# A graph layer with a mixture of experts: shared tiles first, routing between them, and tile words of four items

## The edit

Routing and mixture become one stage. The shared expert's five tiles no longer gather: their rows are taken from the turned rows `xfT`, which are kept in the space of `x_rows` once those are written out. The weights of the shared expert are split into parts ahead of tile 0; choosing the experts and counting positions come around tile 0, slots and tables before tile 1, the scatters between the tiles of GpSimd, the merge of the slot lists after the hidden part of tile 3. The position counts use float16 operands. In the graph layers a word holds the node tiles of both ends of four items, and is read twice an octet, where two words of eight items were read at its start.

```diff
-    def node_tiles(pe, g):
-        words = [pe.value_load(tile_words[0:1, c, bass.ds(g, 1)], min_val=0, max_val=(T - 1) * (8 ** G - 1) // 7)
-                 for c in range(2)]
-        return [[((word >> (3 * u)) & 7).with_bounds(min_val=0, max_val=T - 1) for u in range(G)] for word in words]
+    def node_tiles(pe, q):
+        word = pe.value_load(tile_words[0:1, bass.ds(q, 1)], min_val=0, max_val=36 * (64 ** 4 - 1) // 63)
+        return [[((word >> (6 * u + 3 * side)) & 7).with_bounds(min_val=0, max_val=T - 1) for side in range(2)]
+                for u in range(4)]
...
                     def octet(g, again):
-                        tiles = node_tiles(pe, g)
                         for i in range(4):
+                            if i % 2 == 0:
+                                tiles = node_tiles(pe, g * 2 + i // 2)
                             sums(i, g * 4 + i, tiles, again or i >= 2)
...
             @block.sync
             def _(sp):
+                for lo, hi in APART:
+                    sp.dma_start(total_rows[0:N, :].rearrange("(t p) d -> p t d", p=P)[lo:hi],
+                                 x_rows[lo:hi]).then_inc(total_out, 16)
...
+                for c in EARLY:
+                    sp.dma_start(w1_in_rows[:, c, :], fc1_w[0, c * 128:(c + 1) * 128, :]).then_inc(w1_in[c], 16)
...
+                sp.wait_ge(xf_ok, T)
+                (token_rows <- xf)
+                for c in LATE:
+                    sp.wait_ge(w1_ok, c + 1 - RAW)
+                    sp.dma_start(w1_in_rows[:, c % RAW, :], fc1_w[0, c * 128:(c + 1) * 128, :]).then_inc(w1_in[c], 16)
+                sp.wait_ge(first_ok, 1)
+                (choice_token <- first, zeros; slot_token of the shared tiles <- shared_i; w2 of expert 0)
+                sp.wait_ge(tables_ok, 1)
+                for c in range(TOP):
+                    sp.wait_ge(scattered[c], 16 * T)
+                    (parts <- choice_token[c])
+                sp.wait_ge(merged, 1)
+                (slot_token of the routed tiles <- first_i, and wait)
                 groups = sp.value_load(last_group[0:1, 0:1], min_val=TOP, max_val=X)
-                sp.wait_ge(xg_in, 16)
                 load_w1(row_of(group_expert, 1, X - 1), 1)
...
             @block.gpsimd
                 tile(0, 0, False, False)
                 tile(1, 0, True, False)
-                with pool.Fori(2, end + 1) as j:
+                pool.wait_ge(choice_set, 16 * TOP)
+                pool.wait_ge(slots_ok, 1)
+                scatter_choices(range(0, 8))
+                tile(2, 1, True)
+                scatter_choices(range(8, TOP * T))
+                tile(3, 2, True)
+                tile(4, 3, True)
+                end = final_tile(pool)
+                with pool.Fori(SHARED, end + 1) as j:
                     tile(j, j - 1, True)
...
             @block.tensor
+                turn_rows()
+                scores()
-                turn_tokens(0, False)
                 first_product(0, 0, range(KD), False)
-                turn_tokens(1, True)
+                positions()
+                for j in range(1, SHARED):
+                    step(j, j > 1)
+                pe.wait_ge(tables_ok, 1)
+                end = final_tile(pe)
-                step(1, False)
-                with pe.Fori(2, end + 1) as j:
+                with pe.Fori(SHARED, end + 1) as j:
                     step(j, True)
...
             @block.scalar
+                act.wait_ge(x_var, 1)
+                nc.scalar.activation(x_std[:], x_mv[:, :, 1], ACT.Sqrt, bias=eps[0:P, :]).then_inc(x_std_ok, 1)
+                shared_parts(EARLY)
+                act.wait_ge(xf_ok, T)
+                act.wait_ge(total_out, 48)
+                for n in range(2 * T):
+                    (xfT <- bank[3 + n % 4], in the space of x_rows)
+                copy_tokens(0)                      # xgT_hi <- xfT for a shared tile
+                shared_parts(LATE)
+                act.wait_ge(exp_in, 1)
+                nc.scalar.activation(pr[:], pr[:], ACT.Exp).then_inc(exp_out, 1)
+                copy_tokens(1)
+                hidden(0)
+                act.wait_ge(shared_out, 16)
+                for j in range(1, SHARED):
+                    step(j, j > 1)
...
             @block.vector
+                rows_and_first()
+                shared_parts(EARLY)
+                token_parts(0, False)               # xgT_lo <- xfT - xgT_hi for a shared tile
+                shared_parts(LATE)
+                choose()
+                token_parts(1, True)
+                dve.wait_ge(x_turned_ok, 2 * T)
+                dve.wait_ge(token_out, 48)
+                hidden(0, False)
+                dve.wait_ge(w1_ok, KD)
+                slots_and_tables()
+                dve.wait_ge(choice_set, 16 * TOP)
+                for j in range(1, SHARED):
+                    step(j, j > 1)                  # merge() after the hidden part of tile 3
...
```

More of the change, by code:

```diff
@@ L108, in gnn_moe @@
         with moe:
-            mixture(nc, a, out, moe, sb, dram, bank, x_rows, ident, eps, before, ones, total_rows)
+            mixture(nc, a, out, moe, sb, dram, bank, x_space, x_rows, ident, eps, before, ones, total_rows)
 def row_stats(nc, chain, src, width, stats, mv):
@@ L512, in tile_word @@
                 def tile_word():
[L513 to L518, removed]
+                    link(nc.vector.scalar_tensor_tensor(out=item_tile[0:1, 0, :], in0=item_tile[0:1, 1, :], scalar=8.0,
+                                                        in1=item_tile[0:1, 0, :], op0=ALU.mult, op1=ALU.add))
+                    by_quad = item_tile[0:1, 0, :].rearrange("o (g u) -> o g u", u=4)
+                    link(nc.vector.tensor_copy(words_f[:], by_quad[:, :, 0]))
+                    for u in range(1, 4):
+                        link(nc.vector.scalar_tensor_tensor(out=words_f[:], in0=by_quad[:, :, u], scalar=float(64 ** u),
+                                                            in1=words_f[:], op0=ALU.mult, op1=ALU.add))
                     link(nc.vector.tensor_copy(tile_words[:], words_f[:]))
@@ L805, in sums @@
                                             psum[0:EB, to + lo:to + hi], pick[:, i, v, side * EB:(side + 1) * EB],
-                                            parts[side][half][:, bass.ds(tiles[side][2 * i + v], 1), lo:hi]
+                                            parts[side][half][:, bass.ds(tiles[2 * (i % 2) + v][side], 1), lo:hi]
                                             .rearrange("p o d -> p (o d)"),
@@ L1129, in graph_layers, with mixture @@
         kept.close()
-def mixture(nc, a, out, moe, sb, dram, bank, x_rows, ident, eps, before, ones, total_rows):
+def mixture(nc, a, out, moe, sb, dram, bank, x_space, x_rows, ident, eps, before, ones, total_rows):
     def mb(name, shape, dt=F32):
@@ L1449, in fb @@
             return sb(name, shape, dt, ff)
-        xg = fb("xg", [S, D])
+        work = fb("work", [128, T * D])
+        xf = work[0:P, :].rearrange("p (t d) -> p t d", t=T)
+        h = work[:, 0:FF]
+        hT = work[:, FF:2 * FF].rearrange("p (k s) -> p k s", k=KF)
+        xg = work[:, 2 * FF:2 * FF + D]
+        xfT = x_space[:, 0:KD * N].rearrange("p (k n) -> p k n", k=KD)
         slot_idx = fb("slot_idx", [S, 2], I32)
@@ L1462, in mixture @@
         std, rstd = fb("e_std", [S, 1]), fb("e_rstd", [S, 1])
+        gw = fb("gw", [128, KD, X])
+        gbias = fb("gbias", [P, X])
+        x_mv, x_stats = fb("r_mv", [P, T, 2]), fb("r_stats", [P, 2, 6])
+        x_std, x_rstd = fb("r_std", [P, T]), fb("r_rstd", [P, T])
+        pr = fb("pr", [P, T, X])
+        m = fb("m", [P, T])
+        eq = fb("eq", [P, T, X])
+        chosen = fb("chosen", [P, TOP, T, X])
+        sel = fb("sel", [P, T, X], F16)
+        before16 = fb("before16", [P, P], F16)
+        ones16 = fb("ones16", [P, P], F16)
+        pos = fb("pos", [P, T, X])
+        total = fb("total", [P, X])
+        tiles = fb("tiles", [P, X])
+        more = fb("more", [P, X])
+        ends = fb("tile_ends", [P, X])
+        one_x = fb("one_x", [P, X])
+        iota_x = fb("iota_x", [P, X])
+        iota_j = fb("iota_j", [1, NTAB])
+        expert_f = fb("expert_f", [1, NTAB])
+        some = fb("some", [P, X])
+        ordinal = fb("ordinal", [P, X])
+        group_f = fb("group_f", [1, X + 1])
+        slot_f = fb("slot_f", [P, TOP, T])
+        token_id = fb("token_id", [P, T], I32)
+        choice = fb("choice", [P, TOP, T, 2])
+        first, zeros = (y[0:NTAB, c * 2 * S:(c + 1) * 2 * S].rearrange("j (s o) -> j s o", o=2) for c in range(2))
+        first_f = fb("first_f", [NTAB, S])
+        row_is_shared = fb("row_is_shared", [NTAB, S])
+        shared_i = fb("shared_i", [SHARED, S, 2], I32)
+        spare_f = fb("spare_f", [NTAB, S])
+        g_in, x_var, x_std_ok, xf_ok, total_out, token_out = (
+            sem(s) for s in ("g_in", "x_var", "x_std_ok", "xf_ok", "total_out", "token_out"))
```

(232 more changed lines are left out.)

386 lines of the change are left out of this document (104 added, 282 removed).

## The program it belongs to

```python
x = x + gnn(layernorm(x), src, dst, ...)          # two GATv2 layers: per edge leaky_relu(fs[src] + fd[dst]) . attn
xf = layernorm(x)
scores = xf @ gate_w + gate_b                     # 768 -> 16
scores[:, 0] = -1e9                               # expert 0 is shared, never chosen
topv, topi = top_k(softmax(scores), 3)
combine = scatter(topi, topv); combine[:, 0] += 1.0
h = layernorm_e(gelu(xf @ fc1_w[e] + fc1_b[e]))   # 768 -> 1536, per expert
y = h @ fc2_w[e] + fc2_b[e]                       # 1536 -> 768
x = x + sum_e combine[:, e] * y[e]
```

## The kernel as it stood

| | before |
|---|---|
| median of three runs | 2307.88 us |
| the profiled execution | 2301.37 us, span 2299.8 us |
| TensorE busy, matmul (PE) | 1805.3 us (79%) |
| VectorE busy (DVE) | 1339.9 us (58%) |
| ScalarE busy (ACT) | 830.9 us (36%) |
| GpSimd busy (POOL) | 883.4 us (38%) |
| 1254 to 1354 us (routing, start of the mixture) | PE 22.71 us, DVE 44.36 us busy; granted clock 0.53 |
| 1354 to 1500 us (shared tiles) | PE 136.88 us busy; granted clock 0.95 |
| 1500 to 2300 us (routed tiles) | PE 728.12 us busy; granted clock 0.97 |

### Its profile

How to read it: one execution, slowest core, us unless ns; L and a number is a source line. 1 busy time by engine, 2 the same in 40 slices (tenths; PEclk the granted TensorE clock), 3 DMA queues, 4 the chain that set the end, 5 groups by cost and what they waited for, 6 DMA issues and landing times. The chain is left out here.

```text
span 2299.8 us, 36124 instructions
## 1 busy us (share of the span) xinstructions
PE 1805.3 (79%) x8100; PEld 1327.2 (58%) x8101; DVE 1339.9 (58%) x1788; ACT 830.9 (36%) x1837; POOL 883.4 (38%) x895
## 2 busy tenths in 40 slices
PE   0468868999477689998944339999999998999995
PEld 0335557777366447777722327766676666666663
DVE  7977758888598335555526614455535476457542
ACT  1450047767355114333311202333323345225331
POOL 3790026655412005566511134433344333333431
PEclk9999979999778799999967569999999999999998
DMA  9400031111350302211121611257623688656754
GB/s 295 103 3 1 1 82 44 39 43 39 70 146 23 117 15 47 40 38 41 37 61 42 206 58 22 60 195 229 212 88 87 209 309 288 224 175 212 241 157 137
DMA packets 102475, 255.07 MB, mean 111 GB/s; under 512 B 33449, under 2 KB 34207, under 8 KB 101642
## 3 DMA queue, kind: packets, MB, share of 16 engines
q1 hardware_dynamic: 61000, 202.40, 26.6%
q0 software_dynamic: 22704, 23.94, 5.3%
q10 hardware_dynamic: 18720, 28.09, 4.9%
HBM read 223.52 MB, written 32.75 MB: 111 GB/s over the span
## 5 line engine op out<-in xcount | busy, mean ns | idle before, releaser
L1646 PE MATMUL psum<-w,hT 128*128 128x384 f32 x1344 | 446.3, 489 | 0.0
L769 POOL DMA_INDIRECT logit_tab<-logit,idx x352 | 340.3, 967 | 263.3 <-issue 105.0
L1646 PEld LDWEIGHTS psum<-w,hT 128*128 128x128 f32 x1344 | 255.2, 192 | 168.0 <-issue 3.5
L804 PE MATMUL psum<-fs_hi,pick 125*128 x704 | 247.1, 351 | 82.6 <-ACT pick L849 54.4
L1168 DVE TENSOR_TENSOR w_lo<-w_in_rows,w_hi 128x1536 fp32r<-128x1536 f32 x96 | 173.2, 1857 | 175.0 <-ACT w_hi L1165 175.0
L804 PE MATMUL psum<-fd_hi,pick 125*128 x704 | 255.9, 363 | 0.0
L901 DVE SCALAR_TENSOR_TENSOR relu<-psum,attn_s 128x768 f32<-128x768 f32 x176 | 161.6, 955 | 141.5 <-PE psum L804 104.8
L804 PE MATMUL psum<-fd_lo,pick 125*128 x704 | 240.7, 342 | 0.0
L804 PE MATMUL psum<-fs_lo,pick 125*128 x704 | 240.4, 341 | 0.0
L1545 POOL PARTITION_BROADCAST all_rows<-row x112 | 201.8, 1802 | 91.3 <-DMA row<-in_L_ffn_ln_b 67.0
L804 PEld LDWEIGHTS psum<-fs_hi,pick 125*128 125x128 f32 x704 | 134.5, 191 | 125.0 <-issue 102.6
(11 more groups left out here) (307 smaller groups left out, 3038.7 us busy)
## 6 DMA issues: line engine op xcount, KB each, us to landing
w_in_rows<-in_L_ffn_fc_w SPq DMA_DIRECT2D x96, 768.0 KB, 6.4
w<-in_L_ffn_fc_w SPq DMA_DIRECT2D x96, 768.0 KB, 8.4
rows<-row_tab ACTq DMA_DIRECT2D x92, 256.0 KB
logit_tab<-absent SPq DMA_DIRECT2D x5, 2187.5 KB
pair<-logit_tab SPq DMA_DIRECT2D x5, 2187.5 KB
logit_tab<-logit,idx POOLq DMA_INDIRECT x352
weights<-in_L_gnn_W1s SPq DMA_DIRECT2D x1, 2304.0 KB
weights<-in_L_gnn_W1d SPq DMA_DIRECT2D x1, 2304.0 KB
```

What stands on the lines that cost most here:

```text
L769: nc.gpsimd.indirect_dma_start(logit_tab[k], bass.IndirectOffsetOnAxis(ap=idx[:, u:u + 1], axis=0), logit[:, u, :], None).then_inc(scatter ...
L804: last = nc.tensor.matmul(psum[0:EB, to + lo:to + hi], pick[:, i, v, side * EB:(side + 1) * EB], parts[side][half][:, bass.ds(tiles[side][ ...
L1646: last = nc.tensor.matmul(bank[3 + b][:, 0:HALF], hT[:, c, :], w2[:, c, b * HALF:(b + 1) * HALF], start=(c == 0), stop=(c == KF - 1))
```

## Expected

The prediction took TensorE's wait for the routing, then TensorE at about 30 us a tile, as the bound. From 2307.9 us it took off 70 for the first routed tile and 2 for the words: 2236 us, range 2216 to 2256.

## On the chip

Faster: a run takes 3.4% less time than it did.

The changed kernel takes 2227.41 us (median of four runs, 2215.01 to 2237.94) where the kernel before took 2306.35 us (four runs, 2296.56 to 2308.24). The ratio is 0.9661 with a 95% interval of 0.9631 to 0.9692: 78.9 us faster, by the interval 71 to 85 us. The profiled execution of the changed kernel took 2237.94 us (span 2236.4), the slowest of the four.

What follows compares the result with a forecast made beforehand.

Steps and rivals of the forecast that it cites:

- The first product at 1287, 67 us earlier: Start of the mixture on TensorE: first product forecast at 1287 instead of 1354, 67 us earlier.
- The first weight slices: Ahead of the first product: weight slices forecast at 1274, with the residual rows, as many bytes, going ahead of them.
- the scores: Ahead of the first product: split, turned copies and scores behind the weight slices at 1274, forecast at 1287.
- Choosing between tile 0 and tile 1, in the time that the gather took: Between shared tiles 0 and 1, VectorE and TensorE: choosing experts and counting positions fit the time tile 1's gather took.
- Tables under the second product: VectorE beside TensorE in the shared tiles: 15 us of tables lie under the 16 us of the second product.
- Thirty us a tile, and the routed weights in time: From the second tile on: the same 30 us a tile; routed weights, asked for at about 1400, in time for the switch.
- the first routed tile 70 us earlier: End of the shared tiles: first routed tile forecast at 1434 instead of 1504, 70 us earlier.
- The words of the graph layers, 2 us: Start of octets in the graph part: eight numbers unpacked twice instead of sixteen once, 2 us off all 44 octets together.
- the strongest way to a slower kernel: Octet starts: the gap is word-load latency, each half costs 2 us again, 88 us in all, 2326 us; chance of slower 0.03.

## Looking back

### Why the prediction was right, and where its steps were off

The prediction was 2236 us with a range of 2216 to 2256; 2227.41 was measured. The direction, the main mechanism and the size hold. Inside the sum several terms missed, and that they nearly cancel is luck: the first product came some 5 us later than forecast, the second tile followed it 9 us sooner, and the step that carries the tables was 4 us too long.

**The main cause.** Before the change, the routing stood ahead of the mixture, and TensorE waited through it. With the change, the tables, the scatters, the merge and the write of the slot lists run while TensorE multiplies the shared expert's tiles, which need none of them. With the routing put ahead of the first product again and all else of the change kept, the kernel took 2270.25 us in place of 2227.41 (ratios to the kernel before 0.9854 and 0.9661, so 1.93%, 44.5 us), and the traces give 45.65 us for the same. This is more than half of the gain. The expectation for that run, 2265 to 2285 us, was worked out from the lengths of the scatters, the tables, the loads and the merge.

**The rest of the stage.** 23.3 us come without any overlap. About 13 lie ahead of the first product (99.8 against 86.7 us from the start of the stage). By the traces of the kernel before and of the one with the routing put ahead, the write of the slot list, the barrier, the gather and its turn took 15.5 us (1338.61 to 1354.15) in the first, and in the second the same write released TensorE after 2.7 us (1335.06 to 1337.79). The small float16 counts took 2.5 us from the choice to the first copy of VectorE, where the float32 ones took 8.7, and the fifteen scatters 21.0 us from the first start to the last, where they took 24.3. Against that, the weights' split and the scores brought the choice itself about 9 us later. The other 10 us lie in the tiles: the second shared tile no longer waits for its gather (18.9 us from the first product of the first tile to that of the second, before 25.8), and the four steps from there to the first routed tile took 120.8 us in place of 124.1, as the next three tiles lost their six transposes and the wait for new weights at the first routed tile fell from 2.07 to 0.91 us. How much each of these is worth was read from the traces and not tried apart.

**The first product at 1287, 67 us earlier: mis-sized.** It came at 1295.63, or 1291.8 with the 3.8 us taken off by which this stage began later, so 62.3 us earlier. The first weight slices came as forecast: the split of the third began at 1277.40, or 1273.6 with the 3.8 us off, where 1274 was put. From there to the first product the forecast had 13 us, and it took 18.2. The term that was too small is the scores: their sixty matmuls took 12.62 us, 5.2 us more than the 7.44 us of the profiled kernel before, which is all that the forecast was short. The granted clock was 0.50 over them, the lower of its two levels (1.2 GHz); before it was 0.88, a mean over both levels. Ahead of them TensorE had stood idle for 10.35 us, because ScalarE copies the turned rows only behind the split of the slices: TensorE had filled its four banks of PSUM (the memory that matmuls write) with turned rows and waited for the first copy to free one. No run tried the copies ahead of the split; they also need the residual rows written out first.

**Choosing between tile 0 and tile 1, in the time that the gather took: better than forecast.** The choice ran from 1295.93 to 1304.14, wholly under the first product of tile 0. The second shared tile started 17.95 us after the first; the forecast left 27 us for that (147 from the first product to the first routed tile, less four steps of 30).

**Tables under the second product: mis-sized.** The prediction put 15 us of tables under 16 us of second product. The tables took 19.2 us (1319.30 to 1338.50) and began 10.8 us ahead of the second product, which ran from 1330.09. The hidden part of tile 1 behind them on VectorE came so late that TensorE waited 2.14 us at 1347.88. That step took 34.3 us in place of about 30; with all the routing put ahead of the first product, and so no tables beside it, the same step took 30.66 us.

**Thirty us a tile, and the routed weights in time: held.** The three steps from the third tile to the sixth take 91.04 us (1438.92 - 1347.88). The weights of the first routed expert were asked for at 1406.11, where about 1400 was forecast, and the wait at the switch was 0.84 us, before it was 2.07. The step's result, the first routed tile 70 us earlier, was measured at 69.0.

**The words of the graph layers, 2 us: the size held, its reason was not settled.** The prediction took the gap at the start of an octet for the unpacking of the numbers, so that splitting it gives almost nothing, and named as the strongest way to a slower kernel that it is the latency of a load, which would cost 2 us again with each half. That did not come: in the octets read, a gap with one word and eight numbers is 0.79 to 1.24 us, one with two words and sixteen numbers 1.51 to 2.01. Halving the gap halved both the words and the numbers in it, so these rows don't tell which of the two takes the time; either way the sum for an octet stays. The new words alone gave a ratio of 0.9979 (0.9962 to 0.9995), which is 4.8 us with an interval of 1 to 9; taken out of the whole change they cost about 2 us (ratio 0.9669 in place of 0.9661, with intervals that overlap). From SyncE's last transfer ahead of the first layer's octets to its first one behind them it is 326.9 to 327.5 us in the three traces with new words, 327.8 and 329.9 in the two with old ones; the second layer shows no such order.

**What stays open.** The median moved 78.9 us, the stage 69.0 and the words 2 to 5. The remaining 5 to 8 us are about what the interval of 71 to 85 us leaves uncertain, and the traces don't place them: the time of the routed tiles alone differs between the five traces from 789.0 to 799.2 us, with no order by what was changed.

### What to carry to other kernels

When a chain of small steps decides what the large work shall do, look for a part of that large work that doesn't depend on the decision, put it first, and set the chain into the idle time of the engines beside it: here five tiles of TensorE's work hid 45 us of tables, scatters and lists. What then held TensorE up here was the order of instructions on the helper engines: 10.35 us behind ScalarE's split, 2.14 us behind VectorE's tables. So ask of each of them what the pacing engine waits for next; whether another order would have won that time was not tried. Gathering rows that are already in order, through memory, has a price at the start of a pipeline, where nothing hides it: in the kernel with the routing put ahead, whose shared tiles gather nothing, the second tile started 7 us sooner after the first than before the change.

### What the runs showed of the hardware that was not expected

Small operations of VectorE took four to ten times as long while GpSimd spread a row over the partitions. In the kernel after, VectorE first, then GpSimd, from the timelines of each engine:

```profile
1319.78 1.29 DVE L1795 TENSOR_SCALAR tiles<-total 125x16 f32<-125x16 f32 x1
1321.10 0.17 DVE L1797 TENSOR_SCALAR more<-total 125x16 f32<-125x16 f32 x1
...
1322.36 1.66 DVE L1797 TENSOR_SCALAR more<-total 125x16 f32<-125x16 f32 x1
...
1325.19 0.93 DVE L1807 TENSOR_TENSOR eq<-chosen,pos 125x80 f32<-125x80 f32 x1
```

```profile
1317.69 3.35 POOL L1363 PARTITION_BROADCAST all_rows<-row  x1 [1.11 <-DVE work L1710]
...
1322.16 1.83 POOL L1363 PARTITION_BROADCAST all_rows<-row  x1
...
1325.12 1.04 POOL L1363 PARTITION_BROADCAST all_rows<-row  x1
```

Each of the three long operations ends with a broadcast to within 0.04 us: 1321.07 and 1321.04, 1324.02 and 1323.99, 1326.12 and 1326.16. In the kernel with all the routing ahead of the first product the same operations ran with no broadcast beside them:

```profile
1299.87 0.17 DVE L1795 TENSOR_SCALAR tiles<-total 125x16 f32<-125x16 f32 x1
...
1301.34 0.17 DVE L1797 TENSOR_SCALAR more<-total 125x16 f32<-125x16 f32 x1
...
1302.67 0.24 DVE L1807 TENSOR_TENSOR eq<-chosen,pos 125x80 f32<-125x80 f32 x1
```

So the three lost 3.3 us, and the tables as a whole took 15.9 us there (1299.39 to 1315.30) in place of 19.2, the same 3.3 us less. The kernel before took 14.9 us for its tables (1299.98 to 1314.88); the other 1.0 us is there without broadcasts too. The Trainium skill, page "SBUF — State Buffer", section "Who interferes with whom", says that VectorE and GpSimd share one pair of ports as an exclusive lock, held for a whole instruction, and that scalar operations and operations of two tensors can need it. These rows agree.

The scores' matmuls, the same sixty, took 7.44 us at a granted clock of 0.88 in the kernel before and 12.62 us at 0.50 in the changed one. With the new words alone, whose routing is that of the kernel before, they took 10.20 us at 0.63:

```profile
1266.21 5.71 PE L1311 MATMUL psum<-ident,xf 125*128 125x125 f32 x30 [32.70 <-DVE xf L1341]
1271.76 10.20 PE L1318 MATMUL psum<-gw,xfT 128*125 128x16 f32 x60
```

In these two traces of the old routing the thirty transposes ahead of the scores ran in one go; in the three of the new one a pause of 9.7 to 10.4 us stood after the twelfth, and the clock stayed at its lower level through all of the scores. So the pause may have cost more than itself, but as the scores differ by 2.8 us between two traces without it, its share of the 5.2 us is not shown.
